# Attention's exponentials with the bias as an immediate of the instruction instead of a pointer to a column

**Trace summary.** The page is one execution under the profiler, slowest core; times in us unless marked ns, Lnnn a source line. Parts: engine busy times, 40 slices in busy tenths (PEclk is TensorE's granted clock), DMA queues, the critical chain, the costliest instruction groups (busy, mean ns, idle before and its releaser), DMA issues.

```text
span 4034.1 us, 52620 instructions; the slowest of 8 cores (4024.6 to 4034.1 us)
## 1 busy us (share of the span) xinstructions
PE 3647.5 (90%) x18464; PEld 1568.3 (39%) x18464; DVE 1549.1 (38%) x2202; ACT 1450.5 (36%) x1600; POOL 83.3 (2%) x104
## 2 busy tenths in 40 slices
PE   0499999999999763899999999999999999999995
PEld 0244333433433131344444444444444444444443
DVE  4423333333333225334343433434343343433444
ACT  3079999999999730111111111111111111111110
POOL 0000000000000000000000000000000000000000
PEclk9999999999999985999999999999999999999997
DMA  7400000000000044132220323212132321212204
GB/s 234 120 9 9 1 9 9 1 9 9 1 1 1 22 145 79 29 48 40 33 41 14 48 40 48 40 27 42 20 48 40 47 40 22 42 32 40 40 1 167
DMA packets 100937, 165.92 MB, mean 41 GB/s; under 512 B 28096, under 2 KB 69072, under 8 KB 100688
## 3 DMA queue, kind: packets, MB, share of 16 engines
q0 software_dynamic: 83216, 95.46, 16.0%
q1 hardware_dynamic: 17472, 67.11, 4.7%
HBM read 240.70 MB, written 16.78 MB: 64 GB/s over the span
## 4 chain that ended last, share of the span: by engine, by line
PE 87%; DVE 4%; issue 3%; DMA 3%; ACT 2%; DVEq 0%; POOL 0%; ACTq 0%; SPq 0%; POOLq 0%
PE psGU L526 19%; PE psGU L533 19%; PE psD L512 18%; PE psS L403 8%; PE psO L414 7%; PE psO L420 5%; PE psP L384 4%; PE psP L389 3%; DMA xst<-xf 1%; PE psC L448 1%; ACT PT L577 1%; PE psT L368 1%; DMA out<-obuf 1%; DMA co_sb<-co 1%; DVE xnst L636 1%
## 5 line engine op out<-in xcount | busy, mean ns | idle before, releaser
L577 ACT ACTIVATE PT<-psS,consts 128x1024 bf16<-128x1024 f32 x1024 | 1106.8, 1125 | 211.9 <-PE psS L403 204.0
L612 ACT ACTIVATE gs_sb<-psGU 128x512 bf16<-128x512 f32 x440 | 262.8, 597 | 2066.1 <-PE psGU L526 2060.4
L526 PE MATMUL psGU<-xn2T,wgh 128*128 128x512 bf16 x3520 | 843.1, 383 | 0.1
L533 PE MATMUL psGU<-xn2T,wuh 128*128 128x512 bf16 x3520 | 835.0, 380 | 0.0
L512 PE MATMUL psD<-prod,wdh 128*128 128x512 bf16 x3520 | 814.8, 379 | 11.1 <-DVE prod L823 10.9
L815 DVE TENSOR_TENSOR us_sb<-psGU,ce_sb 128x512 bf16<-128x512 f32 x352 | 243.4, 691 | 918.3 <-PE psGU L533 918.3
L526 PEld LDWEIGHTS psGU<-xn2T,wgh 128*128 128x128 bf16 x3520 | 346.1, 99 | 423.4 <-issue 15.2
L512 PEld LDWEIGHTS psD<-prod,wdh 128*128 128x128 bf16 x3520 | 338.6, 98 | 438.3 <-issue 50.9
L533 PEld LDWEIGHTS psGU<-xn2T,wuh 128*128 128x128 bf16 x3520 | 345.6, 98 | 419.7 <-issue 7.8
L806 DVE TENSOR_TENSOR yacc<-yacc,psD 128x512 f32<-128x512 f32 x608 | 416.8, 685 | 164.9 <-PE psD L512 162.0
L403 PE MATMUL psS<-QTp,KTp 64*128 64x512 bf16 x2048 | 399.5, 385 | 14.3 <-ACT PT L577 1.5
(11 more groups left out here) (108 smaller groups left out, 1109.4 us busy)
## 6 DMA issues: line engine op xcount, KB each, us to landing
xst<-xf SPq DMA_DIRECT2D x16, 2048.0 KB, 9.0
wgh<-wg POOLq DMA_DIRECT2D x8, 1536.0 KB, 15.2
wuh<-wu POOLq DMA_DIRECT2D x8, 1536.0 KB, 25.2
wdh<-wd POOLq DMA_DIRECT2D x8, 1536.0 KB, 31.9
wgh<-wg POOLq DMA_DIRECT2D x8, 1280.0 KB, 13.3
wuh<-wu POOLq DMA_DIRECT2D x8, 1280.0 KB, 21.3
wdh<-wd POOLq DMA_DIRECT2D x8, 1280.0 KB, 26.6
xo<-xf SPq DMA_DIRECT2D x4, 2048.0 KB, 11.5
```

Of the source, the lines that this page charges most:

```text
L526: mm = pe.matmul(pg[:], wgh[b][:, dt, ft * 128:(ft + 1) * 128], xn2T[:, dt, ch * 512:(ch + 1) * 512], start=(dt == 0), stop=(dt == NDT - 1))
L533: mm = pe.matmul(pu[:], wuh[b][:, dt, ft * 128:(ft + 1) * 128], xn2T[:, dt, ch * 512:(ch + 1) * 512], start=(dt == 0), stop=(dt == NDT - 1))
L577: act.activation(PT[:, g % NPT, :], psS[g % 2][:], AF.Exp, bias=C_M12, scale=0.125).then_inc(s_exp, 1)
L612: act.activation(gs_sb[:, jig % 2, :], psGU[(2 * jig) % 4][:], AF.Silu).then_inc(s_silu, 1)
```

**Timings so far.**

| what | value |
|---|---|
| time, median of 3 (range) | 4036.37 us (4034.86 to 4524.16) |
| the profiled execution | 4035.7 us, span 4034.1 us |
| spans of the 8 cores | 4024.6 to 4034.1 us |
| busy PE / DVE / ACT | 3647.5 / 1549.1 / 1450.5 us |
| granted TensorE clock, mean of the slowest core | 0.969 |
| exponentials of attention, 1024 of them | from 223.7 to 1389.8 us |

**Reference program.**

```python
Q, K, V = circulant(xn, wq), circulant(xn, wk), circulant(xn, wv)   # 16 heads of 64
attn_logits = jnp.einsum('bqhd,bkhd->bhqk', Q, K) * 64 ** (-0.5)
attn_weights = jax.nn.softmax(attn_logits, axis=-1)
x = x + circulant(jnp.einsum('bhqk,bkhd->bqhd', attn_weights, V), wo)
x = x + moe(layernorm(x))
```

**Modification.** The bias operand of the 1024 exponentials becomes the number -12.0. The column of the constants that held it is still filled and is no longer read.

```diff
                 act.wait_ge(s_qk, g + 1)
                 if g >= NPT:
                     act.wait_ge(s_pv, g - NPT + 1)
-                act.activation(PT[:, g % NPT, :], psS[g % 2][:], AF.Exp, bias=C_M12,
+                act.activation(PT[:, g % NPT, :], psS[g % 2][:], AF.Exp, bias=-12.0,
                                scale=0.125).then_inc(s_exp, 1)
```

**After the run.** The kernel needs nearly the same time, 0.35% less.

| what | before | after |
|---|---|---|
| lowest execution | 4033.99 us | 4020.58 us |
| ratio of the two, 95% interval | | 0.9965 [0.9949, 0.9981] |
| first exponential's start to last one's end, core 2 | 1167.5 us | 1152.9 us |
| of it, each of pairs 2 to 7 | 148.27 us | 147.65 us |
| of it, the last pair | 130.2 us | 120.1 us |

The kernel is 0.35% faster, some 14 us. The last three lines of the table are worked out from the records of the 1024 exponentials: a pair goes from the end of the pair before to the end of its 128th exponential. The gain lies in attention, 14.6 us on this core, and 10.1 us of it in the last pair.

A forecast was written before the change was run, and what follows sets the result against it. Attention was taken as bound by TensorE in steps with projections, by ScalarE in 184 without; 184 x 0.09 = 16.6 us, less 1 to 2 us, about 15 us off 4036, gave 4021 us, range 4014 to 4034 us.

The forecast's parts named there:

- The price of the column: In each exponential's bias operand: the pointer costs about 90 ns, so an exponential falls from 1125 to about 1035 ns.
- The doubt, at 25%, that the column's fetch is hidden in the overlap of neighbours: In steps ScalarE paces: the period stays 1.00 us, nothing is gained, 4036 us; chance 25%.
- That steps with projections give nothing: Attention steps carrying projections of the next pair: TensorE sets the pace, 1.08 us with one matmul; shorter exponentials only lengthen ScalarE's wait.
- the 204 us that the forecast gave as waits of these steps: In attention steps with projections: ScalarE is through earlier and waits for scores, 204 us in all.
- That TensorE could go at 0.86 us without projections: Steps without projections: 1.08 us less one 512-column matmul of about 0.22 us, so TensorE allows 0.91 us steps.
- The sum of about 15 us: Attention's 184 steps without projections: 0.09 us each, 16.6 us, less 1 to 2 us for TensorE's slower catching up after chunk ends.
- the last eight, as forecast: In each of the seven pairs before the last: the last 8 steps have no projections and are paced by ScalarE.
- The time of 4021 us: Whole kernel: about 15 us off 4036 us, range 4014 to 4034 us; within 2% given 0.98.
- The fear of a lower granted clock behind attention: Stages behind the last pair: granted mean falls from 0.969 by a hundredth, adding some 25 us, 4046 us; no separate chance given.

**Why the prediction was right.**

The main cause: fetching the -12 from a column cost each exponential about 88 ns that the overlap with the exponential before it did not hide, and where attention has no projection work (the last of the eight pairs of heads, and a few steps around the end of each other pair) ScalarE sets the pace. There a step, one exponential, fell from 1.005 to 0.917 us. With the immediate in the 184 exponentials of steps without projections alone the kernel took 0.9968 of the time before, with it in all 1024 0.9965, and with it in the 840 others alone 1.0007, no gain that can be told from none.

- **The price of the column, forecast at about 90 ns from like shapes with and without one (685 against 597 ns, 307 against 216 ns): right.** The mean exponential went from 1125 to 1036 ns, and adding a second column, for the scale, brought it from 1125 to 1210 ns. The rows of the forecast differ in more than it said: 685 ns is Identity and 597 ns SiLU, and at 307 ns the column is the scale and not the bias; the price came out the same. The Trainium skill, page "ScalarE: Activation LUTs", section "What ACT_TABLE_LOAD costs", gives about 93 ns for each pointer operand. The 85 to 91 ns measured here lie a little below that.
- **The doubt, at 25%, that the column's fetch is hidden in the overlap of neighbours: refuted.** The steps of the last pair came every 0.917, 1.005 and 1.097 us with no, one and two columns, so every column costs its full price back to back. An exponential with the immediate that follows a pause takes about 1.024 us and one per 0.917 us is done, 0.107 us of overlap, and it is there without any column. The same section of the Trainium skill has back-to-back instructions overlap by about 93 ns. The overlap measured here is 14 ns more.
- **That steps with projections give nothing, because TensorE sets their pace: right.** Their scores still follow each other after 1.08 us with one projection matmul between and 1.29 us with two, and the 112 steps from the 9th to the 120th of a pair take 130.63 us before and after. The shortening became idle time of ScalarE, 276.2 instead of 211.9 us before the exponentials. One reading was off: of the 204 us that the forecast gave as waits of these steps, 151 us are a single wait ahead of the first exponential of all.
- **That TensorE could go at 0.86 us without projections: right, and shown.** With half of each exponential of the last pair left out, its steps took 0.86 us, and the pair 113.0 us against 120.1.
- **The sum of about 15 us (184 steps by 0.09 us, less 1 to 2 us because TensorE catches up more slowly after a chunk's end): right, with two corrections.** At the paces measured, the last pair's 128 steps by 0.088 us are 11.3 us, and it gained 10.1: at its four chunk starts ScalarE waits 2.0 us in all instead of 1.0 us for scores, which come late because TensorE first has to wait for VectorE's copies. In the other pairs the exponentials that now come every 0.917 us are not the last eight, as forecast. They are the last five of a pair and the first four of the next, for TensorE makes scores two steps ahead; the fifth of the next then follows after 1.70 us instead of 1.57. So each of pairs 2 to 7 gained 0.62 us, where eight steps would have given 0.70. In all, attention shortened by 14.6 us.
- **The time of 4021 us: met, in part by luck.** It was counted from 4036 us, while the executions before that are compared lie at 4034.0 to 4036.4 us, and 14 us came off instead of 15.
- **The fear of a lower granted clock behind attention: it did not come.** From the end of attention on, core 2 shows 0.96 after and 0.95 before, and over the whole kernel 0.971 and 0.969.

**What to carry to other kernels.**

A constant bias or scale belongs in the instruction: each column cost ScalarE about 90 ns here, the same for 16 columns of data (307 against 216 ns) as for 1024 (1125 against 1036 ns), and between exponentials of 1024 columns back to back nothing of it was hidden. What that is worth is counted in steps, not in instructions: find the stretches in which the engine is busy throughout and the next step waits for it, and multiply there only; some 800 of the 1024 exponentials here were shortened for nothing. A wait of another engine inside such a stretch, as TensorE's for VectorE's copies here, takes a part of the gain back (1 of 11 us in the last pair). The price can be read beforehand from rows of one shape with and without a column.

**What the runs showed of the hardware.**

A recorded duration on ScalarE is not its pace. The same immediate exponential reads 1025 ns on the mean in steps with projections, where it mostly waits for scores, and 1083 ns where it runs back to back (with the column 1116 and 1171 ns), though the pace there is 0.917 us: in a row without waits the records begin earlier and earlier before the one in front of them has ended, in the kernel after by 0.10 us at first and by 0.22 us some ten exponentials later. The pace has to be taken from ends, or from the engine that is fed.
